# Attention batch by batch in items of eight heads, with the weight products made once and kept in memory

### What does this kernel compute?

```python
def _L0_xattn_ref(query, kv, Wq, bq, Wkv, bkv, Wo, bo):
    q = (query @ Wq + bq).reshape(B, L, NKV, G, HDIM)
    k_, v_ = jnp.split(kv @ Wkv + bkv, 2, axis=-1)
    k = k_.reshape(B, Lk, NKV, HDIM)
    v = v_.reshape(B, Lk, NKV, HDIM)
    scores = jnp.einsum('blkgd,bmkd->bkglm', q, k) * scale
    attn = jax.nn.softmax(scores, axis=-1)
    o = jnp.einsum('bkglm,bmkd->blkgd', attn, v).reshape(B, L, NHEAD * HDIM)
    return o @ Wo + bo
def _L0_ffn_ref(x, w12, b12, w3, b3):
    x12 = jnp.einsum('bsk,mk->bsm', x, w12) + b12
    x1, x2 = jnp.split(x12, 2, axis=-1)
    x4 = jax.nn.silu(x1) * x2
    return jnp.einsum('bsm,nm->bsn', x4, w3) + b3
x = x + jnp.tanh(g_xattn[0]) * _L0_xattn_ref(_layernorm(x, axis=-1), ctx_4096, ...)
x = x + jnp.tanh(g_ffn[0]) * _L0_ffn_ref(_layernorm(x, axis=-1), ...)
```

### What was edited?

Attention now goes one batch at a time, in 16 items: four sets of eight heads for each of four batches, each item with four tiles of 128 tokens, so that scores are 512 columns wide. Beside batch 0, M and V of each set of heads are made for all four batches at once. The part of batch 0 goes straight to its place; that of batches 1 to 3 goes to staging slots (two for M, four for V) and is stored by GpSimd's queue to device memory, from where the later items load it (2 MB of M and 2 MB of V for each item) and split it into high and low parts. M is made by matmuls 256 columns wide in place of 128. The second layer norm is made beside the next batch's attention, its transposed high and low parts are stored to device memory, and the feed-forward of all tokens, still in two passes of 1,024 tokens, comes at the end and loads them.

```diff
-PASSES = 2
-PB = BATCH // PASSES
-HK = GH * KEYS
-KC = HK // P
+SG = 4
+SH = HEADS // SG
+NK = SH * KEYS
+KC = NK // P
+NI = BATCH * SG
+NS = NI * T
+W_RING = 6
+V_SLOTS = 4
+M_SLOTS = 2
...
+def bank_turns():
+    order = [("K", j) for j in range(KVJ)]
+    for k in range(NS + 2):
+        if k < SG * T and k % T == 0:
+            order.append(("C", k // T))
+            for n, turn in enumerate(key_turns(k // T)):
+                order.append(turn)
+                if k == 0 and n % 8 == 7:
+                    order += token_turns("L1", 0, n // 8)
+        b, at = divmod(k, SG * T)
+        if k < NS and at >= SG * T - T and b + 1 < BATCH:
+            order += token_turns("L1", b + 1, at - (SG * T - T))
+        if k < NS and 2 <= at < 2 + T and b >= 1:
+            order += token_turns("L2", b - 1, at - 2)
+        if k >= 2:
+            order += attend_turns(k - 2)
+        if k < SG * T and k % T == 1:
+            order += value_turns(k // T)
+    for p in range(PASSES):
+        if p == 0:
+            for t in range(T):
+                order += token_turns("L2", BATCH - 1, t)
+        order += out_turns(p)
+    return order
+TURNS = bank_turns()
+AT = {turn: n for n, turn in enumerate(TURNS)}
...
+        m_stage = [at(f"m_stage{s}", [P, BATCH - 1, MC, KEYS], F32, (168, 120)[s] * KB) for s in range(M_SLOTS)]
+        v_stage = [at(f"v_stage{s}", [P, HID], F32, (168, 172, 120, 124)[s] * KB) for s in range(V_SLOTS)]
...
+        def free_m_stage(eng, sg, h):
+            n = sg * M_STORES + h
+            s = h % M_SLOTS
+            if n >= M_SLOTS:
+                eng.wait_ge(m_stored[s], 16 * (n // M_SLOTS))
+            if sg >= 1 and h < M_SLOTS:
+                for v in (2 * s, 2 * s + 1):
+                    eng.wait_ge(v_stored[v], 16 * (sg * V_STORES // V_SLOTS))
+        def free_v_stage(eng, sg, k, b):
+            n = v_store(sg, k, b)
+            s = n % V_SLOTS
+            if n >= V_SLOTS:
+                eng.wait_ge(v_stored[s], 16 * (n // V_SLOTS))
+            if n % V_STORES < V_SLOTS:
+                eng.wait_ge(m_stored[s // 2], 16 * ((sg + 1) * M_STORES // M_SLOTS))
...
+        @block.sync
...
+                source = wq_v[sg, n] if n < SH else wo_v[sg, n - SH]
+                sp.dma_start(w_ring[:, unit % W_RING, :], source).then_inc(w_in[unit % W_RING], 16)
...
+            for i in range(SG, NI):
+                b, sg = divmod(i, SG)
+                if i == SG:
+                    for s in range(M_SLOTS):
+                        sp.wait_ge(m_stored[s], 16 * (SG * M_STORES // M_SLOTS))
+                else:
+                    sp.wait_ge(m_ready, (i - SG) * MP)
+                sp.dma_start(m_raw[:, :, :, :], m_dram[b - 1, sg]).then_inc(m_in, 16)
+                if i == SG:
+                    for s in range(V_SLOTS):
+                        sp.wait_ge(v_stored[s], 16 * (SG * V_STORES // V_SLOTS))
+                else:
+                    sp.wait_ge(v_ready, (i - SG) * 4)
+                load_score_bias(i)
+                sp.dma_start(v_raw[:, :, :], v_dram[b - 1, sg].rearrange("k p n -> p k n")).then_inc(v_in, 16)
...
+        @block.gpsimd
...
+                    pool.dma_start(m_dram[:, sg, :, h].rearrange("b p c m -> p b (c m)"),
+                                   m_stage[s][:, :, :, :].rearrange("p b c m -> p b (c m)")).then_inc(m_stored[s], 16)
...
+                        wait_both(pool, ("V", sg, k, 1, b))
+                        pool.dma_start(v_dram[b - 1, sg, k], v_stage[n % V_SLOTS][:, :])\
+                            .then_inc(v_stored[n % V_SLOTS], 16)
...
-            def scores(q, g, t):
...
-                    mm = three_pass(ps_s[t % 2][:, 0:HK], xt_hi[:, c, tok], xt_lo[:, c, tok],
-                                    m_hi[:, c, b, :], m_lo[:, c, b, :], c == 0, c == MC - 1)
...
+        @block.tensor
...
+            def key_product(turn):
+                _, sg, h, c2 = turn
+                unit = sg * 2 * SH + h
+                if c2 == 0:
+                    wait_weights(unit)
+                free_bank(turn)
+                for c in range(2):
+                    n = 2 * c2 + c
+                    mm = pe.matmul(on(turn)[:, c * CTX:(c + 1) * CTX],
+                                   w_ring[:, unit % W_RING, n * P:(n + 1) * P], keys_sb[:, h // GH, :],
+                                   start=True, stop=True)
+                mm.then_inc(w_ready, 1)
+            def value_product(turn):
+                _, sg, k, half, b = turn
+                unit = sg * 2 * SH + SH + 2 * k
+                if half == 0 and b == 0:
+                    if k == 0:
+                        pe.wait_ge(values_in, 16 * (sg + 1))
+                    wait_weights(unit)
+                    wait_weights(unit + 1)
+                free_bank(turn)
+                for u in range(2):
+                    mm = pe.matmul(on(turn)[u * KEYS:(u + 1) * KEYS, :],
+                                   values_sb[:, 2 * k // GH, b * KEYS:(b + 1) * KEYS],
+                                   w_ring[:, (unit + u) % W_RING, half * HALF:(half + 1) * HALF],
+                                   start=True, stop=True)
+                mm.then_inc(w_ready, 1)
...
+            def scores(n):
+                i, t = divmod(n, T)
+                b, sg = divmod(i, SG)
+                if n >= 2:
+                    pe.wait_ge(s_free, n - 1)
+                if sg == 0:
+                    pe.wait_ge(dve_turn, DVE_TURN[("L1", b, t, 1)])
+                if b == 0 and t == 0:
+                    pe.wait_ge(dve_turn, DVE_TURN[last_key(sg)])
+                for c in range(MC):
+                    if b >= 1 and t == 0 and c % 2 == 0:
+                        pe.wait_ge(m_ready, (i - SG) * MP + c // 2 + 1)
+                    mm = three_pass(ps_s[n % 2][:, :], x_hi[:, t, c, :], x_lo[:, t, c, :],
+                                    m_hi[:, c, :], m_lo[:, c, :], c == 0, c == MC - 1)
+                    if t == T - 1 and c % 2 == 1 and c < MC - 1:
+                        mm.then_inc(m_used, 1)
+                mm.then_inc(s_ready, 1)
...
+            for n in range(NS + 2):
+                b, at_step = divmod(n, SG * T)
+                if b == 0 and n % T == 0:
+                    score_bias(n // T)
+                    for m, turn in enumerate(key_turns(n // T)):
+                        key_product(turn)
+                        if n == 0 and m % 8 == 7:
+                            transpose_tokens("L1", 0, m // 8)
+                if n < NS:
+                    scores(n)
+                if 1 <= n <= NS:
+                    transpose_probs(n - 1)
+                if n < NS and at_step >= SG * T - T and b + 1 < BATCH:
+                    transpose_tokens("L1", b + 1, at_step - (SG * T - T))
+                if n < NS and 2 <= at_step < 2 + T and b >= 1:
+                    transpose_tokens("L2", b - 1, at_step - 2)
+                if n >= 2:
+                    attend(n - 2)
+                if b == 0 and n % T == 1:
+                    for turn in value_turns(n // T):
+                        value_product(turn)
...
+        @block.scalar
...
+            def key_product_out(turn):
+                _, sg, h, c2 = turn
+                ps = on(turn)[:, :].rearrange("p (c b m) -> p c b m", c=2, b=BATCH)
+                s = h % M_SLOTS
+                wait_made(act, turn)
+                if c2 % 2 == 0:
+                    if c2 == 0:
+                        free_m_stage(act, sg, h)
+                    nc.scalar.activation(m_stage[s][:, :, 2 * c2:2 * c2 + 2, :].rearrange("p b c m -> p c b m"),
+                                         ps[:, :, 1:BATCH, :], ACT.Copy)
+                nc.scalar.activation(m_hi[:, 2 * c2:2 * c2 + 2, h * KEYS:(h + 1) * KEYS], ps[:, :, 0, :], ACT.Copy)\
+                    .then_inc(act_turn, 1)
...
+            def split_m_hi(i, piece):
+                act.wait_ge(m_in, 16 * (i - SG + 1))
+                if piece < MP - 1:
+                    act.wait_ge(m_used, (i - 1) * (MP - 1) + piece + 1)
+                else:
+                    act.wait_ge(s_ready, i * T)
+                c = slice(2 * piece, 2 * piece + 2)
+                nc.scalar.activation(m_hi[:, c, :].rearrange("p c (h m) -> p c h m", h=SH),
+                                     m_raw[:, :, c, :].rearrange("p h c m -> p c h m"), ACT.Copy)\
+                    .then_inc(m_hi_ready, 1)
...
+        @block.vector
...
+            def key_product_out(turn):
+                _, sg, h, c2 = turn
+                ps = on(turn)[:, :].rearrange("p (c b m) -> p c b m", c=2, b=BATCH)
+                hi = m_hi[:, 2 * c2:2 * c2 + 2, h * KEYS:(h + 1) * KEYS]
+                dve.wait_ge(act_turn, ACT_TURN[turn])
+                if c2 % 2 == 1:
+                    if c2 == 1:
+                        free_m_stage(dve, sg, h)
+                    nc.vector.tensor_copy(
+                        m_stage[h % M_SLOTS][:, :, 2 * c2:2 * c2 + 2, :].rearrange("p b c m -> p c b m"),
```

(280 more changed lines are left out.)

1522 lines of the change are left out of this document (647 added, 875 removed).

### What does the profiler show before the change?

How to read it: one execution, slowest core, us unless ns; L and a number is a source line. 1 busy time by engine, 2 the same in 40 slices (tenths; PEclk the granted TensorE clock), 3 DMA queues, 4 the chain that set the end, 5 groups by cost and what they waited for, 6 DMA issues and landing times.

```text
span 1634.4 us, 26202 instructions
## 1 busy us (share of the span) xinstructions
PE 1595.9 (98%) x9376; PEld 1346.1 (82%) x9376; DVE 894.2 (55%) x1758; ACT 482.4 (30%) x830; POOL 189.1 (12%) x116
## 2 busy tenths in 40 slices
PE   7999999999999899999999999999999998999998
PEld 7878888888888788888877898798798787888886
DVE  7877666666666952221137666666666686222211
ACT  3623223223223443231164313313313335222200
POOL 5700000000000430002022000000000025000110
PEclk9999999999999999999999999999999999999999
DMA  9433023023021031112554203203113003111142
GB/s 323 154 144 113 7 106 112 6 106 112 6 106 46 31 137 48 48 64 87 178 179 159 81 33 112 73 39 112 67 46 112 29 17 136 64 64 64 46 141 78
DMA packets 53995, 146.67 MB, mean 90 GB/s; under 512 B 7408, under 2 KB 11696, under 8 KB 53936
## 3 DMA queue, kind: packets, MB, share of 16 engines
q1 hardware_dynamic: 46096, 121.53, 21.1%
q10 hardware_dynamic: 4768, 13.90, 2.4%
q0 software_dynamic: 3072, 10.49, 1.6%
HBM read 126.99 MB, written 18.91 MB: 89 GB/s over the span
## 4 chain that ended last, share of the span: by engine, by line
PE 93%; DVE 3%; issue 2%; ACT 1%; DMA 0%; DVEq 0%; ACTq 0%; SPq 0%
PE ps_s L526 11%; PE ps_s L528 11%; PE ps_s L527 11%; PE ps_o L526 10%; PE ps_o L528 10%; PE ps_o L527 10%; PE ps_t L528 4%; PE ps_t L527 4%; PE ps_t L526 4%; PE ps_w L579 3%; PE ps_s L571 3%; PE ps_w L571 3%; PE ps_t L579 3%; PE ps_t L632 2%; DVE xt_lo L1047 1%
## 5 line engine op out<-in xcount | busy, mean ns | idle before, releaser
L526 PE MATMUL ps_s<-work_hi,xt_hi 128*128 128x256 f32 x1024 | 292.6, 286 | 1.2 <-DVE work_lo L1053 1.2
L528 PE MATMUL ps_s<-work_hi,xt_lo 128*128 128x256 f32 x1024 | 289.7, 283 | 0.0
L527 PE MATMUL ps_s<-work_lo,xt_hi 128*128 128x256 f32 x1024 | 289.6, 283 | 0.0
L1169 DVE SCALAR_TENSOR_TENSOR acc<-ps_o,tanh_g,acc 128x512 f32<-128x512 f32 x256 | 190.8, 747 | 45.5 <-PE ps_o L528 36.6
L526 PE MATMUL ps_o<-work_hi,pt_hi 128*128 128x512 f32 x512 | 211.5, 413 | 0.0
L526 PEld LDWEIGHTS ps_s<-work_hi,xt_hi 128*128 128x128 f32 x1024 | 195.9, 191 | 15.6 <-issue 13.1
L528 PE MATMUL ps_o<-work_hi,pt_lo 128*128 128x512 f32 x512 | 201.1, 393 | 0.0
L527 PE MATMUL ps_o<-work_lo,pt_hi 128*128 128x512 f32 x512 | 200.5, 392 | 0.0
L527 PEld LDWEIGHTS ps_s<-work_lo,xt_hi 128*128 128x128 f32 x1024 | 196.1, 192 | 2.5
L528 PEld LDWEIGHTS ps_s<-work_hi,xt_lo 128*128 128x128 f32 x1024 | 196.1, 191 | 0.0
L1090 DVE TENSOR_TENSOR probs<-ps_s,sbias 128x256 f32<-128x256 f32 x128 | 54.3, 424 | 201.9 <-PE ps_s L528 201.8
(11 more groups left out here) (119 smaller groups left out, 3027.3 us busy)
## 6 DMA issues: line engine op xcount, KB each, us to landing
wo_sb<-wo SPq DMA_DIRECT2D x32, 1024.0 KB, 5.2
wq_sb<-wq_t SPq DMA_DIRECT2D x14, 2048.0 KB, 7.5
w_raw<-w SPq DMA_DIRECT2D x32, 512.0 KB, 4.0
wkv_sb<-wkv SPq DMA_DIRECT2D x16, 512.0 KB, 6.4
acc<-x ACTq DMA_DIRECT2D x16, 512.0 KB, 5.3
x_scratch<-acc POOLq DMA_DIRECT2D x16, 512.0 KB, 2.9
w_raw<-w SPq DMA_DIRECT2D x32, 256.0 KB, 2.9
resid<-x_scratch SPq DMA_DIRECT2D x32, 256.0 KB, 2.9
```

What stands on the lines that cost most here:

```text
L526: pe.matmul(ps, w_hi_ap, m_hi_ap, start=first, stop=False)
L527: pe.matmul(ps, w_hi_ap, m_lo_ap, start=False, stop=False)
L528: return pe.matmul(ps, w_lo_ap, m_hi_ap, start=False, stop=last)
L1169: nc.vector.scalar_tensor_tensor(out=acc[:, t, cols], in0=ps_o[half][:, :], scalar=tanh_g[:, 0:1], in1=acc[:, t, cols], op0=ALU.mult, op1= ...
```

### What were the times without the change?

| what | value |
|---|---|
| time, median of 3 runs | 1636.01 us (1635.68 to 1639.02) |
| the profiled execution, its own time from the first to the last instruction (its span) | 1634.4 us |
| granted TensorE clock, mean share of full speed | 0.996 |
| TensorE busy (matmuls) | 1595.9 us, 98% |
| VectorE busy | 894.2 us, 55% |
| ScalarE busy | 482.4 us, 30% |
| GpSimd busy | 189.1 us, 12% |
| bytes read from / written to device memory | 126.99 MB / 18.91 MB |

### What was expected?

TensorE was taken to bound the kernel, its matmuls covering 98% of the span. From 1636 us, minus 18 (wide scores), minus 10 (uncovered time), plus 14 (M and V stores and loads) gave 1622 us, range 1592 to 1657.

### What happened to the run time?

The kernel now needs 3.0% more time.

The changed kernel takes 1685.43 us (median of 4 runs, 1684.10 to 1686.99) against 1636.15 us before: ratio 1.0298, 95% interval 1.0283 to 1.0312. It is slower by 49 us where 14 us faster was forecast, and lies above the range of 1592 to 1657 us.

The account below looks back on a forecast made before the run.

Parts of the forecast that it names:

- the price of the stores: Beside batch 0, storing M and V while weights load: some 380 against 323 GB/s, put at 14 us added for both together.
- The way named for the other side: GpSimd's queue stores at only 181 GB/s; eight phases of M and V add 58 us, giving 1666 us; chance of slower 0.23.
- Wide scores: In attention's scores, 1,536 matmuls 512 wide replace 3,072 of 256 columns, saving about 18 us.
- That M would gain little from matmuls 256 columns wide: In M, a 256-wide record streams for about 213 ns, twice a 128-wide one's 107 ns, with half as many records: no gain.
- One opening fewer, and feed-forward woven behind the last batch: On TensorE, these two take 10 us off the 38.5 us its matmuls leave uncovered.
- That later items would not wait for their M and V: Attention items after batch 0 need 4 MB in some 42 us; VectorE and ScalarE have room, so no wait expected.

### Why was the prediction wrong?

**Main cause.** Beside batch 0 the products M and V of batches 1 to 3 leave PSUM through two slots of 768 KB and four of 512 KB, and a slot is free again only when its store has landed in device memory. Beside the weight loads that takes 5.5 us for M and 7.5 us for V (medians; up to 8.9 us in one stretch of M), too long for so few slots: ScalarE's copy waits for the slot, the bank is not emptied, TensorE stands. M and V took 25.5 and 32.2 us more than before, 57.7 us, more than the whole loss of 49 us. With the stores cut to 16 columns, and every copy still made, the kernel took 1623.65 us; with full stores and the weight loads cut instead it took 1629.72 us; with a third slot for M in two of the four sets, those sets fell from 36.1 and 37.1 to 30.4 and 31.1 us while the fourth, with two, took 37.3 us against 38.2. More slots for V were not tried; for V the cause rests on the runs with stores or loads cut or moved.

**The step that failed** is the price of the stores. The forecast added the bytes of stores and weight loads and divided by the rate of the busiest slice of the kernel before (768 KB and 512 KB in 3.4 us, 380 against 323 GB/s), got 20 us for M, granted V something like it, let slots and ring absorb part of both, and wrote 14 us; 57.7 us were measured. Two things were wrong in it. The rate was no ceiling: it was the mean of a slice of 41 us, and in slices of 3 us the changed kernel moved up to 415 GB/s. And slots do not absorb a late landing, they turn it into a wait: a slot is taken while the matmuls of one head, four banks of PSUM in turn, fill it (3.45 us), through the issue of its store (0.76 us), and until the landing, which with two slots must all fit into two heads, 6.9 us. By this estimate 2.7 us are left for the landing, and no store of M in the changed kernel landed in less than 3.9 us. So ScalarE waits in either case, and what counts, as it is read here, is whether a single wait outlasts the four banks (3.45 us of matmuls) that TensorE may run ahead. With the weight loads cut, ScalarE waited six times in the third set's M, at most 2.4 us, and the stretch was 2.5 us over its matmuls; in the changed kernel it waited only twice, but up to 6.2 us, and the stretch was 9.5 us over.

**The way named for the other side** came near the size by a wrong reason. The prediction's rival said that GpSimd's queue stores no faster than a single store of the kernel before, 512 KB in 2.9 us or 181 GB/s, for 58 us and 1666 us. The loss of M and V was 57.7 us, but the agreement is chance. With the weight loads moved out of the stores' way and every byte and queue kept, the same queue landed 768 KB in 3.9 us (202 GB/s) and 512 KB in 3.5 us, and the time fell to 1657.03 us: it is not slow by itself. With the stores put on the queue that also carries the loads, ahead of them for V, V's loss was gone (27.6 us a set from the second on) and the time was 1650.75 us.

On this the Trainium skill, page "DMA: Bandwidth & Descriptors", section "Queues, rings and completion order", says that each DMA engine takes turns between the queues that have work for it. The runs fit that: 512 KB of V landed in 7.5 us when loads waited in another queue and in 3.8 us when they waited behind it in the same queue. The same page's section "Issuing engines are not separate DMA queues" says that issuing from several engines saves only sequencer time. No run here tests that by itself, since the move to one queue also changed what stands ahead of each store; the two together were worth 35 us.

**Wide scores, forecast at 18 us,** were right: 0.1196 us for 256 columns and 0.229 us for 512 make 16 us over the kernel. (The forecast's own factors, 1,536 times 0.011 us, give 17 us, not 18.) That M would gain little from matmuls 256 columns wide was right too.

**One opening fewer, and feed-forward woven behind the last batch, forecast to save 10 us,** did not show. Outside M, V and the projections the kernel fell by 16.2 us, no more than the wider scores give by themselves: TensorE now waits 10.1 us in all for normalised tiles (five times, the longest 3.0 us), and 5.0 us in the feed-forward for VectorE, which itself waits for a load there. And the projections of keys and values took 57.7 us against 48.4, for a reason that the forecast did not look for. VectorE waited 8.7 us for a square root that ScalarE's program puts behind the 14th weight, with the 12th weight's low part behind it. With that one line moved three weights later the projections took 47.9 us and the kernel 1675.68 us.

**That later items would not wait for their M and V** was right: from 540 us on TensorE's waits are those for normalised tiles and for VectorE named above and 2.0 us more for VectorE's low parts of the second layer norm; none is for M or V.

Left open: the runs that hold back loads, reorder queues and add slots were not combined, so what the change is worth with all three is not measured.

### What carries over to other kernels?

Staging slots carry at most their number times the bytes of one over the time from the first write into a slot to the landing of its store, and that landing has to be taken under the load that will run beside it, not from a lone store: 512 KB went from 2.9 to 7.5 us. When a wait names the engine that empties a bank, follow that engine's own wait, and the next one's, before blaming it. Traffic that nobody waits for yet belongs behind the traffic that holds a buffer: put there in the same queue it gave back 35 us here, put later in time 28 us.

### What did the runs show of the hardware?

The mean rate of a slice of 41 us is no ceiling: 323 GB/s was the highest of the kernel before. GB/s of the changed kernel between 200 and 320 us, in slices of 3 us:

```profile
GB/s 335 214 400 382 202 201 324 285 335 355 327 193 1 0 0 0 5 0 0 0 154 221 391 108 233 403 238 104 401 371 5 268 315 410 396 272 0 0 5 0
```

Slices of 400 GB/s and more stand beside empty ones. In the stall shown in the section on the result all 16 engines were busy, so a store there shared them with loads that could have run in the empty slices.

A stall costs twice. Four M records took 1.03 us before a wait of 4.09 us for a staging slot and 2.05 us right after it: from 335.8 to 338.0 us the granted clock is 0.50, the lower level, 1.2 GHz. By their granted clock the M and V stretches of the second and third set and the M stretch of the fourth lost at most about 11 us so (each length times one minus its clock, 1.8 + 2.3 + 1.9 + 1.8 + 3.4), of 48 us that they took beyond their matmuls. In the runs without such waits the clock of these stretches is 1.00. That idling brings the lower level is what the Trainium skill says too, page "TensorE: Matmul & The Clock Gate", section "What's actually happening".
